# Loading the second tile of x and the vectors from ScalarE's queue in an attention kernel

**Trace summary.** How to read it: one execution, slowest core, us unless ns; L and a number is a source line. 1 busy time by engine, 2 the same in 40 slices (tenths; PEclk the granted TensorE clock), 3 DMA queues, 4 the chain that set the end, 5 groups by cost and what they waited for, 6 DMA issues and landing times.

```text
span 266.5 us, 3648 instructions
## 1 busy us (share of the span) xinstructions
PE 255.6 (96%) x1178; PEld 162.6 (61%) x1178; DVE 176.0 (66%) x304; ACT 145.0 (54%) x225; POOL 177.1 (66%) x102
## 2 busy tenths in 40 slices
PE   5799899999999999999999999999999999989995
PEld 5677686545663747585555546666656565546861
DVE  3788988767954974557939657966772170477834
ACT  2544364567592863345638357363637588823562
POOL 8300917876899598735788799997999999620000
PEclk9889999999999999999999999999999999999999
DMA  6829830310001130000004010000000000001214
GB/s 215 298 48 219 169 70 11 79 41 0 2 1 39 32 90 0 0 2 2 0 0 118 2 40 1 2 0 0 0 0 3 0 2 0 0 1 39 82 39 159
DMA packets 6162, 12.07 MB, mean 45 GB/s; under 512 B 1088, under 2 KB 1280, under 8 KB 6144
## 3 DMA queue, kind: packets, MB, share of 16 engines
q1 hardware_dynamic: 6000, 11.83, 16.2%
q10 hardware_dynamic: 144, 0.01, 0.0%
HBM read 3.42 MB, written 2.10 MB: 21 GB/s over the span
## 4 chain that ended last, share of the span: by engine, by line
PE 88%; DVE 6%; ACT 2%; issue 1%; POOL 1%; ACTq 0%; POOLq 0%
PE ps L1165 22%; PE ps L1149 11%; PE ps L1150 11%; PE ps L1068 10%; PE ps L990 7%; PE ps L992 7%; PE ps L991 7%; DVE mx L874 3%; PE ps L1079 3%; PE ps L1126 3%; PE ps L1132 3%; PE ps L1001 2%; PE ps L1120 1%; DVE hl L846 1%; DVE wl L838 1%
## 5 line engine op out<-in xcount | busy, mean ns | idle before, releaser
L537 POOL TENSOR_TENSOR esum<-esum,ex 128x1024 f32<-128x1024 f32 x47 | 112.2, 2388 | 14.9 <-ACT ex L746 10.9
L874 DVE TENSOR_REDUCE mx<-ps 128x1 f32<-128x512 f32 x128 | 81.9, 679 | 34.1 <-PE ps L1068 33.0
L746 ACT ACTIVATE ex<-ps 128x1024 f32<-128x1024 f32 x64 | 65.3, 1025 | 47.7 <-PE ps L1150 47.0
L1165 PE MATMUL ps<-ex,vt 128*64 128x512 f32 x256 | 59.2, 599 | 0.0
L1149 PE MATMUL ps<-qhh,khl 128*128 128x512 f32 x128 | 51.8, 405 | 0.2 <-ACT ex L746 0.2
L1150 PE MATMUL ps<-q,k 128*128 128x512 f32 x128 | 50.2, 392 | 0.0
L1068 PE MATMUL ps<-khl,qhh 128*128 128x512 f32 x112 | 41.9, 407 | 0.1
L1165 PEld LDWEIGHTS ps<-ex,vt 128*64 128x64 f32 x256 | 16.9, 136 | 32.8 <-issue 29.8
L1149 PEld LDWEIGHTS ps<-qhh,khl 128*128 128x128 f32 x128 | 24.0, 188 | 13.2 <-issue 6.5
L889 DVE RECIPROCAL rden<-rden 128x128 f32<-128x128 f32 x32 | 28.9, 930 | 3.5 <-ACT rden L665 3.0
L1068 PEld LDWEIGHTS ps<-khl,qhh 128*128 128x128 f32 x112 | 20.5, 188 | 13.4 <-DVE mx L874 5.3
(11 more groups left out here) (148 smaller groups left out, 374.6 us busy)
## 6 DMA issues: line engine op xcount, KB each, us to landing
qhh<-qhh SPq DMA_DIRECT2D x20, 128.0 KB, 2.3
xs<-x SPq DMA_DIRECT2D x8, 256.0 KB, 4.9
k<-khl SPq DMA_DIRECT2D x8, 256.0 KB, 3.8
out<-xs SPq DMA_DIRECT2D x8, 256.0 KB, 2.1
khl<-khl SPq DMA_DIRECT2D x4, 256.0 KB, 5.3
wraw<-w_all SPq DMA_DIRECT2D x1, 640.0 KB, 7.2
wraw<-w_all SPq DMA_DIRECT2D x1, 512.0 KB, 5.5
q<-qhh SPq DMA_DIRECT2D x4, 128.0 KB, 2.9
```

Source lines behind the costliest of these rows:

```text
L537: nc.gpsimd.tensor_tensor(e, a, ex[:, g % EXP_BUFS, :], ALU.add).then_inc(summed, 1)
L746: nc.scalar.activation(ex[:, g % EXP_BUFS, :], flat[:, cols(g % 2, 2 * HALF)], ACT.Exp, scale=SCALE).then_inc(exp_done, 1)
L874: nc.vector.tensor_reduce(mx[:, u % 2, j, n:n + 1], w, axis=AX.X, op=ALU.max).then_inc(freed["dve"], 1)
L1165: last = nc.tensor.matmul(ps[half(h), ACC, :], vt[:, p // 2, t, c:c + HC], ex[:, g % EXP_BUFS, cols(h)], start=(t == 0), stop=(t == TILES ...
```

**Timings so far.**

- time, median of 3 runs: 269.49 us (269.29 to 269.91)
- the profiled execution's own time: 268.19 us
- its span: 266.5 us
- TensorE matmuls busy: 255.6 us, 96%
- VectorE busy: 176.0 us, 66%
- ScalarE busy: 145.0 us, 54%
- GpSimd busy: 177.1 us, 66%
- loads of a half tile of x, issue to landing: 4.9 us median

**Reference program.**

```python
# layer 0
h_ = group_norm(x, gn_scale, gn_bias)            # 32 groups of 8 channels, eps 1e-6
q, k, v = (conv1x1(h_, w, b).reshape(b, 4, 64, n) for each of wq, wk, wv)
attn = softmax(einsum('bhcn,bhcm->bhnm', q, k) * C ** -0.5)
x = x + conv1x1(einsum('bhnm,bhcm->bhcn', attn, v), wo, bo)
# layer 1
g_x = maxpool2(conv1x1(x, g_w, g_b)).reshape(b, 128, -1)
f = softmax(einsum('bcn,bck->bnk', x, maxpool2(x)))   # 1024 x 256
y = einsum('bnk,bok->bon', f, g_x)
return batch_norm(conv1x1(y, W_w, W_b)) + x
```

**Change tried.** Both halves of tile 1 are issued from ScalarE's queue, ahead of the vectors, instead of from SyncE's between tile 0 and the weights. VectorE's one wait for the vectors ahead of all its work is replaced by waits at its first readers of them.

```diff
         @block.sync
         def _(sp):
             for b in range(B):
-                for i in range(CC * b, CC * b + CC):
+                for i in range(CC * b, CC * b + (1 if b == 0 else CC)):
                     for n in range(NH):
                         sp.dma_start(xs[:, i, cols(n)], x[i][:, cols(n)]).then_inc(x_loaded[i, n], 16)
                 sp.dma_start(wraw[:, :, W_LOAD[b]], w_all[:, :, W_LOAD[b]]).then_inc(w_loaded[b], 16)
...
         @block.scalar
         def _(act):
+            for n in range(NH):
+                act.dma_start(xs[:, 1, cols(n)], x[1][:, cols(n)]).then_inc(x_loaded[1, n], 16)
             act.dma_start(vec[:], vecs).then_inc(vec_loaded, 16)
...
                     else:
+                        dve.wait_ge(vec_loaded, 16)
                         nc.vector.tensor_tensor(gain[:, c], w[:, 8:10], col(V_SCALE), ALU.mult).then_inc(gain_ready, 1)
...
                 elif kind == "beta":
+                    dve.wait_ge(vec_loaded, 16)
                     if arg:
...
-            dve.wait_ge(vec_loaded, 16)
             for t in tasks:
```

**Predicted.** Start bound by loads of x, VectorE's statistics and TensorE's warming matmuls, the rest by TensorE at 96%. Later statistics, after 0.1 us of slack, leave some 0.7 us: 269.49 + 0.7 = 270.2 us, range 269.4 to 270.9.

**Effect.** Change in run time: +0.43%.

| | before | after |
|---|---|---|
| time, median of 18 runs | 269.88 us (268.32 to 271.25) | 271.25 us (270.35 to 272.51) |
| ratio | | 1.0043, 95% interval 1.0023 to 1.0063 |
| profiled execution: its time, its span | 268.19 us, 266.5 us | 271.89 us, 270.2 us |

The kernel became slower by 0.43%, about 1.2 us (the two medians are 1.4 us apart). The 18 runs of the kernel after lie in two clusters, nine up to 270.66 us and nine from 271.84 us on, and its median of 271.25 us is the middle between them, where no run lies. The two profiled executions are 3.7 us apart, three times as much as the loss, so one pair of traces can't be read off by subtraction.

A forecast was written before the change was run, and what follows sets the result against it.

The forecast's parts named there:

- the sum: Whole kernel: 269.49 us plus 0.7 us of delay at the group mean gives 270.2 us.
- the delay of the group mean: At the start: statistics end at 8.1 us instead of 7.22; after 0.1 us of slack, some 0.7 us is left.
- its passing on: After the group mean: TensorE is 96% of the rest, so a shift there should reach the end.
- The removed wait: VectorE's wait for the vectors before the first bn_stats: at most 0.25 us, behind the warming matmuls 0.1 us at best.
- 0.4 us back for two queues starting quicker: Loads of x: a quicker ramp perhaps returns 0.4 us; tile 0's second half in at 5.0 us, usable about 5.5.
- its last step: From statistics ending at 8.1 us instead of 7.22, less 0.1 us of slack behind the warming, to some 0.7 us.

The follow-up runs named there:

- the kernel with the halves crossed: The whole change, but SyncE loads the first half of tiles 0 and 1, ScalarE the second half of both; 269.53 us against 269.64 us, ratio 0.9996.
- both with late statistics: Kernel before with two, then three unread bn_stats ahead of tile 1's, loads untouched; 270.66 us against 269.64 us (1.0007) and 270.90 us against 269.76 us (1.0023).
- the change refilled: The whole change plus two unread 256 KB loads behind all others on SyncE's queue; 271.54 us against 269.76 us, ratio 1.0039.

**Why the prediction missed.**

The measured 271.25 us lies above the range of 269.4 to 270.9 us. The direction and the move that causes it were right; of the sum, the delay of the group mean was sized too small, its passing on was taken as whole where it was about half, and two things weren't in it: 0.4 us at the end, and the two courses of TensorE's clock.

**Main cause.** The change makes the group mean, on which TensorE waits, start at 8.65 us instead of 7.43, because tile 1's loads on a second queue share the DMA engines with tile 0's. VectorE takes tile 0 first and gets to its second half at 6.17 us instead of 4.57. Of the 1.0 to 1.1 us that the change costs at equal mean clock, 0.6 to 0.7 us comes from this delay and 0.4 us from the last store. With the move of tile 1 alone the kernel took 1.0054 of the time before (1.0030 to 1.0078); with the moved wait alone 1.0002; and with both queues loading, but in the order of use (first halves from one, second halves from the other), the group mean was back at 7.43 us and the ratio 0.9996 (0.9970 to 1.0022). So it isn't the use of a second queue as such, nor the vectors' later landing, but the order in which the pieces arrive. With the loads untouched and VectorE made late by three unread bn_stats, so that the group mean started at 8.60 us, the first score matmul started at 22.26 us, and at 22.35 us with the change: the delay accounts for everything up to there but 0.1 us. The Trainium skill, in "DMA: Bandwidth & Descriptors", section "Issuing engines are not separate DMA queues", says that transfers from any issuing engine run on the same 16 DMA engines and interleave; the trace agrees, with 357 GB/s from two queues against 334 before, when all of x came from one.

**The removed wait: right.** I put it at 0.1 us at best; removing it alone measured 1.0002, with the first bn_stats 0.45 us earlier and the statistics ending no earlier, at 7.54 us.

**The size of the delay: too small.** The sum took 0.4 us back for two queues starting quicker, for which no row stood, and the runs don't bear it out. In the fourth and fifth slice of 0.65 us the four kernels with x on two queues moved 110 and 233 (the change), 186 and 189, 227 and 372, and 277 and 343 GB/s; those with one queue 152 and 292 (the kernel before) up to 279 and 385. None of the four is above the quickest with one queue. In the changed kernel tile 0's second half came at 6.17 us, not 5.5, and the statistics ended at 8.50 us, not 8.1. The first half came a full microsecond late too, which the sum left out. (By the sum's own terms its last step is nearer 0.8 us than 0.7.)

**Passing the delay on one to one: wrong.** I said that a shift of the group mean should reach the end. About half of it did, 0.6 to 0.7 us of 1.2. The clock's late rise doesn't move along with the delayed work, so more matmuls fall behind the rise, where they take 0.23 instead of 0.43 us each. That this came out at the 0.7 us of the sum is luck: a delay taken too small, times a share taken too large. The two kernels with a late group mean and untouched loads seem to say that a delay is free (8.17 us cost 1.0007, 8.60 us 1.0023 with an interval of 1.0000 to 1.0046). But their stretch from the first score matmul to layer 1's last product took 240.52 and 240.35 us, where the seven other kernels have 240.80 to 240.86, and this hides 0.3 to 0.5 us. Why it is shorter isn't shown.

**Left out: the end.** The last store is waited for 2.1 us instead of 1.7 once SyncE's queue holds two transfers fewer. Loading tiles 2 and 3 whole, with nothing else changed in the loads, brought the 2.1 us (and 0.4 us in the time at equal mean clock); giving the changed kernel two spare loads took it back to 1.7 us, and its time at equal mean clock from 270.53 to 270.12 us. Against it stands the kernel with the halves crossed: its trace has the 2.1 us, its time at equal mean clock is only 0.05 and 0.16 us above that of the kernel before.

**Left out: the clock.** Each kernel runs in one of two courses of TensorE's clock, 1.5 us apart (269.43 and 270.97 us before, 270.53 and 271.96 after). It rises to 2.4 GHz within the first 9 us and later drops for a while, or it stays at 1.2 GHz to about 19 us. This decided that the number fell outside the range. The 269.49 us from which the sum started is the median of three runs, all of the faster course; the median of 18 was 269.88. And the 271.25 us is the middle between the clusters of the changed kernel, nine runs up to 270.66 us, inside the range, and nine from 271.84 us on, outside it. The kernels with a late group mean, where TensorE idles behind its warming products, took the slower course in 41 of 66 timed runs (the change, the move alone, both with late statistics, the change refilled), the others, with the kernel before, in 45 of 118, going by the two clusters of times. For the change by itself, 9 of 18 against 8 of the 18 beside it, such a shift isn't shown. The courses are also why the two profiled executions lie 3.7 us apart. The Trainium skill, in "TensorE: Matmul & The Clock Gate", Part 1, says that the array's clock is throttled by default and that activity releases it. The traces agree so far that all of them start at the lower level: the warming products' weight loads take 0.33 us at first, and the same loads 0.19 us at about 30 us in the changed kernel.

**What stays open.** The 0.6 to 0.7 us before the first score matmul is a subtraction, supported by the estimate of 0.65 us from the spacing of matmuls; the kernel before wasn't profiled in the course in which the changed one was, nor the changed one in the other. Why the ramp differs between executions, why the last landing depends on the number of transfers, why the kernel with crossed halves doesn't pay for it, and why unread bn_stats shorten the attention units wasn't settled.

**What to carry to other kernels.**

Where one queue already keeps the DMA engines full, a second issuing queue adds little bandwidth (357 against 334 GB/s here); it changes the order in which pieces land. If a load is split between queues, split it by order of use (first pieces of all, then second pieces of all) and not by consumer: here the first was neutral and the second cost 0.4%. When a control kernel is to show what one delay costs, check in its trace that the rest of it takes as long as before. Before taking a difference of microseconds from one pair of traces, check by the spacing of equal matmuls whether TensorE ran at the same level in both, compare times at like mean clock, and don't start a sum from the median of three runs.

**What was not expected of the hardware.**

- A granted clock of 1.00 in the windows stood beside matmuls at 1.2 GHz: 0.43 us between 512-column matmuls up to 18.98 us in the changed kernel, 0.23 us after. A stretch before the first recorded change isn't told by that column.
- Of a delay of 1.2 us to a matmul on which everything depends, about half reached the end, since the work that it pushed behind the clock's rise ran at twice the rate.
- Two transfers fewer at the start of SyncE's queue made the last store, 260 us later, land 0.4 us later, in four traces of four; nine traces in all sort by this number.
- Two or three bn_stats whose result nobody reads, at 5 to 7 us, went with attention units that took 0.3 and 0.5 us less in all; seven traces without them agree there to 0.06 us.
- The speed at which loads ramp up varies between executions of equal loads: 152, 241 and 279 GB/s in the same slice. With it the group mean varied, from 7.43 to 7.68 us with equal loads of x.
